# A four-layer graph network on one core: half of the last layer's node update moved behind layer 2, destination rows gathered during layer 1's nodes

### Which function is being tuned?

```python
dst = sort(minimum((50000 * uniform(25000) ** 2).astype(int32), 49999))
# layer 1, nodes
h = silu(concat([x, out]) @ upd_W1 + upd_b1) @ upd_W2 + upd_b2 + x @ res_W
h = layernorm(h) * ln_g + ln_b
# layer 2
out = segment_sum((x @ W.T)[src], dst)
# layer 3
neigh = segment_sum(x[src], dst) / maximum(deg, 1)[:, None]
rst = (1 + eps) * x + neigh
h = relu(relu(rst @ W1 + b1) @ W2 + b2)
```

### Which lines change?

1. Layer 1's nodes: GpSimd gathers the destination rows of each edge group from `x2` as soon as the tiles that hold them are stored (a count `need` per group, computed in the first stage), and writes them to a new array `xd`. The copy of the marks goes from GpSimd to ScalarE. `table` is filled with zeros in the first stage, beside the two arrays that were.
2. Layer 2: four gathers per group, five groups ahead; the destination rows come from `xd` by a plain DMA; nodes in tiles of 512 rows, so that only the first 25,088 nodes have their layer 3 here.
3. Layer 3: begins with the remaining nodes, 25 rounds of two halves (the last of one), while GpSimd gathers the source rows of 36 edge groups into 36 buffers; then the edges. The index copies by VectorE are gone: the DMAs read `where_t` and `end_t` directly.

```diff
 def layer1_nodes(...):            # gpsimd; sp does sem_inc(done) for each stored tile
-                    pool.tensor_copy(z[b % Z][:, :, D:D + 1], ag[b][:, :, D:D + 1]).then_inc(marked, 1)
+                def hand_on(j):
+                    pool.wait_ge(fetched[j % V], 64 * (j // V + 1))
+                    pool.dma_start(xd[j * GC:(j + 1) * GC, :]..., rows[j % V][:, :, 0:D]).then_inc(handed[j % V], 16)
+                for j in range(EG):
+                    pool.wait_ge(done, pool.value_load(need_t[0:1, j:j + 1], min_val=1, max_val=NQ))
+                    if j >= V:
+                        pool.wait_ge(handed[j % V], 16 * (j // V))
+                    for k in range(K):
+                        pool.indirect_dma_start(out=rows[j % V][:, k, :], in_=x2[0:N, :], ... dst_i[:, j * K + k] ...)
+                    if j >= 2:
+                        hand_on(j - 2)
...
+                    act.activation(z[b % Z][:, :, D:D + 1], ag[b][:, :, D:D + 1], ACT.Copy).then_inc(marked, 1)
 def layer2(...):
-        R, S, B = 6, 3, 4
+        R, S, B = 6, 3, 5
-                    for k in range(2 * K):
+                    for k in range(K):
                         pool.indirect_dma_start(out=xg[b][:, k, :], out_offset=None, in_=x2[0:N, :], ...)
+                    sp.dma_start(xr[b][:, :, :], xd[ds(j * GC, GC), :]...).then_inc(rows_in[b], 16)
...
                 def group(j, b, i):               # tensor
-                    hidden(j, 0)
-                    turn_nodes(j, b, 1)
+                    hidden(j, b)
+                    if there(j + 1, EG):
+                        turn_nodes(j + 1, (b + 1) % R)
                     turn(j, b)
                     if there(j - 1, EG):
-                        outer(j - 1, 1)
-                    hidden(j, 1)
-                    if there(j + 1, EG):
-                        turn_nodes(j + 1, (b + 1) % R, 0)
-                    if there(j - 1, EG):
+                        outer(j - 1, (b - 1) % R)
                         sums_times_w(j - 1, (b - 1) % R)
-                    outer(j, 0)
 def layer3(...):
+        G, Q, X = 36, EG // 2 + 1, 4
+        NB = lambda q: 1 if q == Q - 1 else 2
+        xg = [t_(f"xg{b}", [P, K, DW]) for b in range(G)]
...
-                over(pool, EG, R, R, group)       # write(j - 2), gather(j + 4)
+                for j in range(G):
+                    gather(j)
+                for b in three:
+                    pool.wait_ge(stored[b], 16 * (len(range(b, Q, S)) + (b == (Q - 1) % S)))
+                for j in range(EG):
+                    write(j)
+                    if j + G < EG:
+                        gather(j + G)
...
+                def node_group(q):                # tensor, all before the edges' turn(0, 0)
+                    node_hidden(q, 0)
+                    if NB(q) == 2:
+                        turn_nodes(q, 1)
+                    if q:
+                        node_outer(q - 1, 1)
+                    if NB(q) == 2:
+                        node_hidden(q, 1)
+                    if q + 1 < Q:
+                        turn_nodes(q + 1, 0)
+                    node_outer(q, 0)
```

More of the change, by code:

```diff
@@ L1121, in layer1_nodes @@
         z = [t_(f"z{b}", [P, K2, DW]) for b in range(Z)]
+        dst_i = t_("dst_i", [P, ET], I32)
+        V = 4
+        rows = [t_(f"rows{v}", [P, K, DW]) for v in range(V)]
         yn = [t_(f"yn{b}", [P, K, D]) for b in range(O)]
@@ L1132, in layer1_nodes @@
                                     "mm", "silued", "mo", "stats", "onormed", "scaled", "shifted", "sums"))
-        cleared, marked = sem("d_cleared"), sem("d_marked")
+        cleared, marked, done, dst_in = sem("d_cleared"), sem("d_marked"), sem("d_done"), sem("d_dst_in")
+        fetched, handed = ([sem(f"d_{n}{v}", pool=True) for v in range(V)] for n in ("fetched", "handed"))
         passed = sem("passed")
@@ L1174, in _ @@
                 over(sp, NQ, R, R, move)
-                for b in range(Z):
-                    sp.wait_ge(stored[b], 16 * len(range(b, NQ, Z)))
+                for q in (NQ - 2, NQ - 1):
+                    landed(q % R, q // R)
             @block.gpsimd
             def _(pool):
[L1180 to L1184, removed]
-                    pool.tensor_copy(z[b % Z][:, :, D:D + 1], ag[b][:, :, D:D + 1]).then_inc(marked, 1)
                 for b in range(Z):
                     pool.memset(z[b][:, :, D:DW], 0.0).then_inc(cleared, 1)
-                pool.wait_ge(cleared, Z)
-                over(pool, NQ, R, R, mark)
+                pool.wait_ge(dst_in, 16)
+                def hand_on(j):
+                    pool.wait_ge(fetched[j % V], 64 * (j // V + 1))
+                    pool.sem_inc(passed, 1)
+                    pool.dma_start(xd[j * GC:(j + 1) * GC, :].rearrange("(k p) d -> p k d", p=P), rows[j % V][:, :, 0:D]).then_inc(handed[j % V], 16)
+                for j in range(EG):
+                    pool.wait_ge(done, pool.value_load(need_t[0:1, j:j + 1], min_val=1, max_val=NQ))
+                    pool.sem_inc(passed, 1)
+                    if j >= V:
+                        pool.wait_ge(handed[j % V], 16 * (j // V))
+                        pool.sem_inc(passed, 1)
+                    for k in range(K):
+                        pool.indirect_dma_start(
+                            out=rows[j % V][:, k, :], out_offset=None, in_=x2[0:N, :],
+                            in_offset=bass.IndirectOffsetOnAxis(ap=dst_i[:, j * K + k:j * K + k + 1], axis=0)).then_inc(fetched[j % V], 16)
+                    if j >= 2:
+                        hand_on(j - 2)
+                for j in (EG - 2, EG - 1):
+                    hand_on(j)
+                for v in range(V):
+                    pool.wait_ge(handed[v], 16 * len(range(v, EG, V)))
             @block.vector
@@ L1378, in outer, with layer2 @@
         return last
-def layer2(nc, a, sem, sb, bank, ident, x2, xe, out, src_t, where_t, gates):
+def layer2(nc, a, sem, sb, bank, ident, x2, xd, xe, out, src_t, where_t, gates):
     with ExitStack() as ctx:
         t_ = lambda name, shape, dt=F32: sb("m_" + name, shape, dt, ctx)
-        R, S, B = 6, 3, 4
-        two, three = range(2), range(S)
+        R, S, B = 6, 3, 5
+        three = range(S)
         n3 = Node3(t_, sem, "m_")
         w = t_("w", [D, D])
-        pairs = t_("pairs", [P, EG * 2 * K], I32)
-        from_i = [t_(f"from_i{b}", [P, 2 * K], I32) for b in range(R)]
+        from_i = [t_(f"from_i{b}", [P, K], I32) for b in range(R)]
         marks, none, src_f = (t_(n, [P, ET]) for n in ("marks", "none", "src_f"))
[L1394 to L1398, removed]
+        xg = [t_(f"xg{b}", [P, K, DW]) for b in range(R)]
+        xr = [t_(f"xr{b}", [P, K, D]) for b in range(R)]
+        nx = [t_(f"nx{b}", [P, K, DW]) for b in range(R)]
+        ln = [Stats(t_, f"ln{b}", 2 * K) for b in three]
+        h = [t_(f"h{b}", [P, K, D]) for b in range(2)]
+        run = [t_(f"run{b}", [D, GC]) for b in range(2)]
         res = [t_(f"res{b}", [P, K, DW]) for b in three]
-        nh = [t_(f"nh{b}", [P, 2 * K, D]) for b in two]
-        nt, ut, vt = ([t_(f"{n}{b}", [D, GC]) for b in two] for n in ("nt", "ut", "vt"))
-        z = [t_(f"z{b}", [P, 2 * K, D]) for b in three]
+        nh = [t_(f"nh{b}", [P, K, D]) for b in range(2)]
+        nt, ut, vt = ([t_(f"{n}{b}", [D, GC]) for b in range(2)] for n in ("nt", "ut", "vt"))
+        z = [t_(f"z{b}", [P, K, D]) for b in three]
         gathered = [sem(f"m_gathered{b}", pool=True) for b in range(R)]
+        rows_in = [sem(f"m_rows_in{b}") for b in range(R)]
         nodes_in = [sem(f"m_nodes_in{b}") for b in range(R)]
@@ L1412, in layer2 @@
         flat = lambda ap: ap.rearrange("p k d -> p (k d)")
[L1413 to L1418, removed]
+        rows4 = lambda ap, j: ap[ds(j * GN, GN), :].rearrange("(p k) d -> p k d", k=K)
         with nc.Block(no_gpsimd_drain=True) as block:
@@ L1429, in store @@
                 def store(j, b):
[L1430 to L1436, removed]
+                    sp.wait_ge(nsums, j + 1)
+                    sp.dma_start(rows4(out, j), z[b % S][:, :, :]).then_inc(stored[b % S], 16)
                 def move(j, b, i):
@@ L1450, in _ @@
                         n3.load(sp, a)
+                for b in range(R):
+                    load_rows(b, b)
                 over(sp, EG, R, R, move)
@@ L1454, in _ @@
                 for b in three:
-                    sp.wait_ge(stored[b], 16 * (len(range(b, EG, S)) + (b == (EG - 1) % S)))
+                    sp.wait_ge(stored[b], 16 * len(range(b, EG, S)))
                     sp.wait_ge(kept[b], 16 * len(range(b, EG, S)))
@@ L1550, in _ @@
                 dve.tensor_tensor(where_t[:, :], none[:, :], marks[:, :], ALU.add)
-                for n in two:
-                    add_nodes(last, last % R, last // R, n)
+                add_nodes(last, last % R, last // R)
                 add_rows(last, last % R, last // R)
@@ L1562, in relu, with node_relu @@
                     ins.then_inc(relued, 1)
```

(173 more changed lines are left out.)

233 lines of the change are left out of this document (128 added, 105 removed).

### What did one profiled run look like?

How to read it: one execution, slowest core, us unless ns; L and a number is a source line. 1 busy time by engine, 2 the same in 40 slices (tenths; PEclk the granted TensorE clock), 3 DMA queues, 4 the chain that set the end, 5 groups by cost and what they waited for, 6 DMA issues and landing times. The chain is left out here.

```text
span 2969.7 us, 47693 instructions
## 1 busy us (share of the span) xinstructions
PE 2033.7 (68%) x10643; PEld 1568.4 (53%) x10643; DVE 1825.5 (61%) x7318; ACT 1745.7 (59%) x3926; POOL 1846.5 (62%) x1834
## 2 busy tenths in 40 slices
PE   4766766466662454544499999749999994666666
PEld 2444444456661332332388888637777773444444
DVE  4444444645552666666488889847777666555555
ACT  3444444333332777777499889748887873444443
POOL 6777776488887777777400000077777755777777
PEclk9999999887775565656599999979999997888888
DMA  5555554355555888888544445245655543222221
GB/s 182 181 193 179 187 187 143 56 69 71 70 68 152 280 269 282 278 271 274 175 153 174 174 174 192 104 128 190 198 180 191 187 153 94 64 71 72 73 74 57
DMA packets 224932, 465.37 MB, mean 157 GB/s; under 512 B 44089, under 2 KB 100070, under 8 KB 224832
## 3 DMA queue, kind: packets, MB, share of 16 engines
q1 hardware_dynamic: 146432, 354.88, 34.3%
q0 software_dynamic: 78400, 109.47, 16.6%
HBM read 276.14 MB, written 195.89 MB: 159 GB/s over the span
## 5 line engine op out<-in xcount | busy, mean ns | idle before, releaser
L1466 POOL DMA_INDIRECT m_xg<-table,m_from_i x392 | 370.9, 946 | 151.0 <-issue 110.1
L435 POOL DMA_INDIRECT a_xg<-in_x,a_cur x392 | 372.7, 951 | 126.9 <-issue 106.7
L662 POOL DMA_INDIRECT agg<-b_tot,b_idx x196 | 308.4, 1574 | 88.1 <-issue 56.9
L504 ACT ACTIVATE a_hs<-a_xg,a_ln_nmr,a_ln_y 128x128 f32<-128x128 f32 x392 | 156.0, 480 | 241.3 <-DVE a_ln_nmr L101 236.2
L1185 POOL COPY d_z<-d_ag 128x8 f32<-128x8 f32 x49 | 9.8, 201 | 435.1 <-DMA table<-d_z 414.7
L1710 POOL DMA_INDIRECT n_xg<-table,n_from_i x196 | 188.0, 959 | 98.1 <-issue 57.0
L889 POOL DMA_INDIRECT agg<-e_res,e_to_i x196 | 201.9, 1030 | 73.1 <-issue 56.2
L1053 PE MATMUL bank<-ident,e_h 128*128 128x128 f32 x196 | 54.6, 434 | 265.4 <-ACT e_h L1002 265.4
L879 POOL DMA_INDIRECT e_ga<-agg,e_from_i x196 | 196.9, 1005 | 60.2 <-issue 58.4
L1720 POOL DMA_INDIRECT out_x<-n_res,n_to_i x196 | 193.4, 987 | 62.4 <-issue 57.7
L79 DVE BATCH_NORM_STATS2 a_ln_st<-a_xg 128x6 f32<-128x256 f32 x196 | 69.7, 417 | 248.4 <-DMA a_xg<-in_x,a_cur 248.2
(11 more groups left out here) (309 smaller groups left out, 6762.1 us busy)
## 6 DMA issues: line engine op xcount, KB each, us to landing
agg<-a_zeros SPq DMA_DIRECT2D x49, 528.0 KB
d_ag<-agg SPq DMA_DIRECT2D x49, 528.0 KB, 5.1
table<-d_z SPq DMA_DIRECT2D x49, 528.0 KB, 3.0
m_nx<-table SPq DMA_DIRECT2D x49, 528.0 KB, 5.8
agg<-a_zeros SPq DMA_DIRECT2D x49, 512.0 KB
e_na<-agg SPq DMA_DIRECT2D x49, 512.0 KB, 6.9
x<-e_na SPq DMA_DIRECT2D x49, 512.0 KB, 6.0
d_x<-x SPq DMA_DIRECT2D x49, 512.0 KB, 4.2
```

Of the source, the lines that this page charges most:

```text
L435: pool.indirect_dma_start(out=xg[b][:, k, :], out_offset=None, in_=a["x"][:, :], in_offset=bass.IndirectOffsetOnAxis(ap=cur[b][:, k:k + 1] ...
L504: act.activation(hs[c][:, k, :], xg[b][:, k, :], ACT.Relu, bias=ln[c].nmr[:, k:k + 1], scale=ln[c].rstd[:, k:k + 1]).then_inc(relued, 1)
L662: pool.indirect_dma_start(out=agg0[:, :], out_offset=bass.IndirectOffsetOnAxis(ap=idx[b % R][:, 2 * n + k:2 * n + k + 1], axis=0), in_=tot ...
L1466: pool.indirect_dma_start(out=xg[b][:, k, :], out_offset=None, in_=x2[0:N, :], in_offset=bass.IndirectOffsetOnAxis(ap=from_i[b][:, k:k + 1 ...
```

### What were the times without the change?

| | |
|---|---|
| median of 3 runs | 2972.53 us |
| the profiled execution's own time | 2971.45 us |
| its span in the trace | 2969.7 us |
| busy: PE, DVE, ACT, POOL | 2033.7, 1825.5, 1745.7, 1846.5 us |
| bytes moved, mean rate | 465.37 MB, 157 GB/s |
| layer 1's nodes: first and last use of their output tile | 1459 to 1926 us |
| layer 2: first and last gather | 1935 to 2425 us |
| layer 3: first gather, end of the span | 2461 to 2970 us |

### What did the forecast say?

It took GpSimd to pace layers 2 and 3, with TensorE nearly as full in layer 2. Layer 2 -170, layer 3 +112 and the rest +24 sum to -34 us: 2940 us, range 2900 to 2985.

### What happened to the run time?

New time over old: 0.9757, so faster.

2901.07 us (2897.06 to 2901.51, 4 runs) for 2973.44 us: ratio 0.9757, 95% interval 0.9744 to 0.9769, 72 us faster. The prediction was 34 us. The profiled execution took 2897.06 us, its span is 2895.3 us.

The account below looks back on a forecast made before the run.

Parts of the forecast that it names:

- Which engine bounds which stage: Before the change: GpSimd paces layers 2 and 3, TensorE nearly as full in layer 2; layer 1's nodes fill TensorE, ScalarE, VectorE.
- Layer 2's pace after the change: Layer 2: 6.5 us a group, 49 groups plus 35 us start and tail, about 355 us for some 525: -170 us.
- Layer 3 by +112: Layer 3: 49 node halves at its front, then 13 edge groups at GpSimd's pace, 36 at 6.8 us: some 620 for 509.
- Layer 1's nodes by +19: Layer 1's nodes: a tail of about 11 us for the last gathers, up to 8 us for marks copied by ScalarE.
- The added zero fill by +5: Ahead of layer 1's nodes: filling another 26 MB with zeros costs about 5 us.
- the predicted +24: Layer 1's nodes and the added zero fill together: 24 us longer.
- The way to end slower: Clock and coupling hold layer 2 and edges to slower paces: adds 64 us, ending near 3000 us; slower overall given 0.24.

### Why the direction was right and the size was not

**The cause of the gain.** Layer 2 was held by two engines at nearly the same length: GpSimd's eight gathers a group (about 10 us) and TensorE's work for 1,024 nodes and 512 edges (9.6 us). The change halves the first by gathering destination rows earlier and brings the second to some 5.7 us (TensorE busy 234.45 of 245 us at 5.94 us a group) by moving nodes to layer 3, so a group falls from 9.81 to 5.94 us and layer 2 from 526.2 to 321.6 us. Layer 1's nodes pay 25 us of that and layer 3 106 us. Neither part gains anything alone: with the destination rows gathered early only, the kernel took 2973.33 us (ratio 1.0006), with the nodes split between layers 2 and 3 only, 3070.41 us; together 2901.07 us.

**Which engine bounds which stage: right for the changed kernel, half right for the one before.** The prediction called the old layer 2 paced by GpSimd, with TensorE nearly as full. In the trace of the kernel before they hold it in turn. The scan of the segment sums occurs once per group, so the distance between its starts is the pace. Up to 2173 us the scans are 9.65 us apart and VectorE waits for TensorE; after that they are 9.9 us apart on average and VectorE waits for the gathers, whose lead of four groups is used up. Who VectorE waited for, up to 2173 us and behind it (us in total, times, longest):

```profile
DVE m_res L1510 <- PE bank L1635: 45.3, 20, 3.5
```

```profile
DVE m_marks L1494 <- DMA m_xg<-table,m_from_i: 62.1, 18, 5.7
```

With the rows gathered early only, four more transposes a group cost 0.43 us of pace and 23 us of time, so TensorE sets the pace there. With the nodes split only, VectorE waits for the gathers in each of 40 groups.

**Layer 2's pace after the change: the step that failed.** The prediction said "I take 6.5 us a group", from 6.3 us of VectorE rounded up, and 355 us for the stage. It was 5.94 us and 321.6 us, which makes 35 us of the 40 us between the predicted -34 and the -74.4 of the two spans: 27 us by the pace, the rest by a start and tail of some 30 us for 35 and by rounding. VectorE was the right engine: one more operation of 0.69 us on it made each group 0.62 us longer and the kernel 31 us slower, while four more transposes (0.44 us a group) cost nothing. The term was sized too large, by the way VectorE's time was summed and by the 0.2 us put on top. In the changed kernel the busy times of VectorE's instructions, added up line by line, make 252.0 / 40 = 6.30 us a group from 2000 to 2240 us, as predicted. But the scans there are (2241.7 - 2000.4) / 40 = 6.03 us apart:

```profile
L1564 DVE TENSOR_TENSOR_SCAN m_run<-gates,m_run,bank x41: 1269/1269/1272, 2000.4 to 2241.7; 128x512 f32<-128x512 f32 x36, 128x512 f32<-128x512 bf16 x5
```

The last groups, which follow faster, bring the mean of the stage to 5.94 us. The sum is too long because records of neighbouring instructions overlap:

```profile
2122.32 0.75 DVE L79 BATCH_NORM_STATS2 m_ln_st<-m_nx 128x6 f32<-128x256 f32 x2
...
2122.99 0.15 DVE L1540 COPY m_marks<-m_xg 128x4 f32 x1
2123.05 0.75 DVE L79 BATCH_NORM_STATS2 m_ln_st<-m_xg 128x6 f32<-128x256 f32 x2
```

Two statistics of 0.42 us each take 0.75 us together, and the next instruction starts 0.67 us after the first. The distances between starts had to be added, which hold the short gaps between dependent instructions too, and nothing on top for stalls: the only waits listed for VectorE in this stretch are 5.5 us on its own statistics. So VectorE's chain was the pace. The Trainium skill's page "Perfetto Trace Analysis", under "Optimizing Scalar/DVE Operations", says that a profiled latency is longer than the engine's busy time, since the write's acknowledgement overlaps with the next instruction. The trace agrees in kind: 0.42 us recorded, 0.34 us from start to start.

**Layer 3 by +112: +106.4, right in sum, by two misses that cancel.** The prediction took 230 us for the nodes at its front: 49 halves at the 4.3 us that TensorE needs (which make 211 us, not the 215 that it wrote) and 15 us to start. They took 255.5 us: a node half took 4.82 us, from (2534.7 - 2303.4) / 48 by the starts of its results. TensorE was sized rightly and a wait was left out. A round's rows are loaded into one of four buffers, and the load is issued only when the result of the round four back has been stored; VectorE turns to those very rows as soon as it has written that result, and its other work stands behind them:

```profile
2419.43 0.68 DVE L1825 SCALAR_TENSOR_TENSOR n_z<-bank,n_nx 128x512 f32<-128x512 f32 x1
...
2420.52 0.43 SPq L1739 DMA_DIRECT2D n_nx<-table  x1
...
2426.81 1.42 DVE L79 BATCH_NORM_STATS2 n_nln_st<-n_nx 128x6 f32<-128x256 f32 x4 [6.71 <-DMA n_nx<-table]
...
2428.74 0.69 DVE L1825 SCALAR_TENSOR_TENSOR n_z<-bank,n_nx 128x512 f32<-128x512 f32 x1
...
2429.49 0.39 PE L1117 MATMUL bank<-n_b2s,n_ones 65*128 65x512 bf16 x1 [3.01 <-DVE n_z L1825]
```

VectorE waited so for 104 us in 19 rounds, and TensorE for VectorE's results for 29 us in 18; without these 29 us a half takes 4.2 us. With six groups' gathers beside them instead of 36, TensorE's wait fell to 19 us and the nodes to 243.9 us, so the gathers make 12 us of the 25. That the order of loads makes the rest is read from the trace; a kernel without that wait was not tried.

The edges took 359.2 us for some 390: the late groups ran at 6.2 us for 6.8, some 22 us of the difference, as the clock was 0.98 (in a group of the kernel before it lay at 0.50 during the transposes) and the hidden layer and transposes took 2.9 us for 4.2. The 13 groups at GpSimd's pace took 134 us (2550 to 2684), predicted 133. With gathers for only six groups ahead the kernel took 3012.75 us, so hiding 30 more groups' gathers beneath the nodes was worth 112 us.

**Layer 1's nodes by +19: +25.2.** The last tile's store is issued 476.3 us after the stage's start for 467.4 before, 8.9 us more, predicted up to 8 for the copy of the marks that ScalarE took over; no run took the copy apart from the gathers beside it. The tail was 16 us longer, predicted 11: SyncE counts a tile as stored only two tiles later, so at the end the twelve gathers of three groups, and their stores, were still to do:

```profile
1931.49 3.06 POOL L1223 DMA_INDIRECT d_rows<-table,d_dst_i  x1 [8.74 <-SPq L1185]
...
1938.31 0.80 POOL L1214 DMA_DIRECT2D xd<-d_rows  x1
1939.41 0.98 POOL L1223 DMA_INDIRECT d_rows<-table,d_dst_i  x1 [0.30 <-issue]
...
1949.01 0.94 POOL L1223 DMA_INDIRECT d_rows<-table,d_dst_i  x1 [0.30 <-issue]
...
1952.69 0.76 POOL L1214 DMA_DIRECT2D xd<-d_rows  x1 [1.15 <-DMA d_rows<-table,d_dst_i]
1959.03 1.01 POOL L1512 DMA_INDIRECT m_xg<-table,m_from_i  x1 [5.58 <-DVE m_from_i L1529]
```

**The added zero fill by +5: nothing.** The stages ahead of layer 1's nodes took 1457.5 us for 1458.9. With layer 1's nodes that makes +23.8 us for the predicted +24, again by misses that cancel.

**The way to end slower** (layer 2 near 7.3 us, edges near 7.5 us a group) did not come: the granted clock was 1.00 in layer 2 and 0.98 in the late edges.

### What carries over to other kernels?

Where two engines are about as full in one stage, moving the work of one of them gains next to nothing, and the parts of a change must be judged together: here +2 and +99 us apart and -72 us together. Take an engine's pace from the distance between starts of its instructions in a stretch where it does not wait for others, since here the sum of recorded busy times was 4% too long (6.30 us for 6.03). To learn whether a full engine is the limit, give it a little more work and look at the pace. Count the lead of a load from the moment that sets it off: by the trace, four buffers gave none here, as the refill waited for a result that VectorE wrote just before it needed the rows.

### What did the runs show of the hardware?

A TensorE row that is busy 100% of a stretch need not set its pace: with four more transposes a group in the changed layer 2 it went from 234.45 to 245.00 of 245 us and neither pace nor time moved, while at 400.00 of 400 us in the kernel with rows gathered early alone the same four transposes cost all of their time. The Trainium skill's page "Perfetto Trace Analysis", under "Identifying the Most-Contended Engine", says that the busy share of matmuls is no good measure of how close a kernel is to its roofline, because pipelined matmuls look smaller in the trace, and points to the weight loads' busy share among others. That the busy share of matmuls says little agrees; the weight loads did not tell the two cases apart here, with 184.48 of 245 us (75%) where four more transposes cost nothing and 200.70 (82%) with them, and 313.82 of 400 us (78%) where they cost all of their time.

TensorE's clock followed its waits. Over layer 3's edges the granted clock was 0.94 with TensorE busy 267 of 359 us, and 0.84 with only six groups gathered ahead, where it was busy 305 of 487 us. In the kernel before, TensorE sat idle for 3.70 us ahead of an edge group's work, the clock then fell to 0.50, and eight transposes took 1.91 us; with 0.80 us idle in the changed kernel it stayed at 1.00, and they took 1.04. So the early gathers also bought clock.

Gathers beside layer 1's nodes took GpSimd 1.16 us on average, with single ones up to 4.1 us, where 0.945 us is their median; why was not tried, and most of that time was hidden.
